# Epsilon on the adjacency's diagonal by GpSimd, and a reload of the diagonal blocks

**Profiler page.** How to read it: one execution, slowest core, us unless ns; L and a number is a source line. 1 busy time by engine, 2 the same in 40 slices (tenths; PEclk the granted TensorE clock), 3 DMA queues, 4 the chain that set the end, 5 groups by cost and what they waited for, 6 DMA issues and landing times.

```text
span 1179.4 us, 17354 instructions
## 1 busy us (share of the span) xinstructions
PE 1149.9 (98%) x5732; PEld 832.9 (71%) x5732; DVE 862.1 (73%) x2018; ACT 685.5 (58%) x1264; POOL 507.1 (43%) x518
## 2 busy tenths in 40 slices
PE   8889999999999999999999999999999999998997
PEld 6676777777677676776777777777767767676554
DVE  6968777788777787578785887777877768855545
ACT  6655664756547566475746666475654856544443
POOL 1523553246631466334642266324663146623332
PEclk9999999999999999999999999999999999999999
DMA  8136100251004510054001620026100340000000
GB/s 273 67 126 232 54 1 1 87 181 55 1 1 134 153 37 1 18 162 143 1 1 38 192 93 1 1 72 197 54 1 1 115 135 1 2 1 19 1 1 19
DMA packets 40056, 78.76 MB, mean 67 GB/s; under 512 B 4768, under 2 KB 23200, under 8 KB 39968
## 3 DMA queue, kind: packets, MB, share of 16 engines
q1 hardware_dynamic: 39824, 77.64, 20.7%
q10 hardware_dynamic: 144, 0.00, 0.0%
HBM read 73.44 MB, written 4.19 MB: 66 GB/s over the span
## 4 chain that ended last, share of the span: by engine, by line
PE 86%; DVE 7%; ACT 3%; issue 1%; POOL 1%; DMA 1%; SPq 0%; DVEq 0%; ACTq 0%
PE bank L862 20%; PE bank L680 10%; PE bank L684 9%; PE bank L681 9%; PE bank L688 8%; PE bank L729 7%; PE bank L719 7%; PE bank L724 7%; PE bank L698 1%; PE bank L764 1%; PE bank L761 1%; PE bank L762 1%; PE bank L799 1%; PE bank L796 1%; PE bank L795 1%
## 5 line engine op out<-in xcount | busy, mean ns | idle before, releaser
L1410 POOL TENSOR_TENSOR gru_work<-gru_work,h 128x512 f32<-128x512 f32 x80 | 105.8, 1323 | 314.7 <-ACT gru_work L1091 314.7
L1383 POOL TENSOR_TENSOR rstd<-vareps,neghalf 128x4 f32<-128x4 f32 (+1 forms) x90 | 93.3, 1037 | 199.7 <-DVE vareps L1164 198.7
L862 PE MATMUL bank<-edges,gn_hi 128*128 128x512 fp8e4 x640 | 165.1, 380 | 0.9 <-ACT gn_hi L1106 0.9
L862 PE MATMUL bank<-edges,gn_lo 128*128 128x512 fp8e4 x640 | 164.3, 379 | 0.0
L719 PE MATMUL bank<-adjT_hi,fn_hi 128*128 128x512 f32 x384 | 125.1, 407 | 1.2 <-ACT fn_hi L1007 0.7
L729 PE MATMUL bank<-adjT_lo,fn_hi 128*128 128x512 f32 x384 | 119.2, 391 | 0.7 <-DVE adjT_lo L1202 0.7
L724 PE MATMUL bank<-adjT_hi,fn_lo 128*128 128x512 f32 x384 | 119.1, 391 | 0.0
L862 PEld LDWEIGHTS bank<-edges,gn_lo 128*128 128x128 f16 x640 | 62.4, 98 | 75.8 <-DVE gn_lo L1280 1.2
L1418 POOL TENSOR_TENSOR h_lo<-h,h_hi 128x512 fp32r<-128x512 f32 x80 | 105.3, 1316 | 6.7
L680 PE MATMUL bank<-h_hi,w_hi 128*128 128x512 f32 x240 | 103.2, 430 | 2.9 <-DVE gru_work L1294 1.8
L862 PEld LDWEIGHTS bank<-edges,gn_hi 128*128 128x128 f16 x640 | 55.9, 98 | 69.2 <-issue 20.6
(11 more groups left out here) (151 smaller groups left out, 2657.8 us busy)
## 6 DMA issues: line engine op xcount, KB each, us to landing
adj_rows<-in_adj_dram SPq DMA_DIRECT2D x64, 512.0 KB, 3.6
adj_cols<-in_adjT_dram SPq DMA_DIRECT2D x58, 512.0 KB, 3.9
xb<-in_x_dram SPq DMA_DIRECT2D x16, 256.0 KB, 4.2
out_dram<-xb SPq DMA_DIRECT2D x16, 256.0 KB, 2.5
hid<-in_adjT_dram SPq DMA_DIRECT2D x2, 512.0 KB, 9.1
adj_rows<-in_adjT_dram SPq DMA_DIRECT2D x1, 512.0 KB, 6.4
sig_or_convT<-in_adjT_dram SPq DMA_DIRECT2D x1, 512.0 KB, 10.2
ca<-in_adjT_dram SPq DMA_DIRECT2D x1, 512.0 KB, 10.7
```

The source lines that it names most:

```text
L862: last = pe.matmul(P_S[c][:, :], piece[:, m, :], edges[:, g % 2, m, half(c)], start=(part == 0 and m == 0 and piece is gn_hi), stop=(part ...
L1383: pool.tensor_tensor(rstd[i][:, ts], vareps[i][:, ts], neghalf[:, ts], ALU.pow).then_inc(rstd_done[i], 1)
L1410: pool.tensor_tensor(z_t[:, c, :], z_t[:, c, :], h[:, half(c)], ALU.mult).then_inc(old_part_done, 1)
```

**Starting point.**

| | before |
|---|---|
| median of 3 runs | 1183.06 us |
| profiled execution, and its span | 1181.19 us, 1179.4 us |
| TensorE (PE) busy | 1149.9 us, 98% |
| VectorE (DVE) busy | 862.1 us, 73% |
| ScalarE (ACT) busy | 685.5 us, 58% |
| GpSimd (POOL) busy | 507.1 us, 43% |
| chain that ended last | PE 86%, DVE 7%, ACT 3% |

**Computes.**

```python
def L0(x, adjacency, epsilon, ...):            # x is relu(layernorm(x))
    agg = epsilon * x + jnp.einsum('bnm,bmd->bnd', adjacency, x)
    h = jax.nn.silu(_rmsnorm(agg @ W1 + b1, rms_weight))
    return h @ W2 + b2
def L1(x, adj, ...):
    h = layer_norm(x, ln_gamma, ln_beta)
    agg = jnp.einsum('bij,bjh->bih', adj, h)
    return x + jax.nn.relu(agg @ W_rel + b_rel + h @ W_root)
def L2(x, adj, weight, bias):
    return jnp.einsum('bnm,bmo->bno', adj, x @ weight) + bias
def L3(x, adj, mask, ...):                     # five steps of a gated unit
    A = (adj != 0).astype(x.dtype)
    for l in range(5):
        agg = jnp.einsum('bij,bid->bjd', A, h @ weight[l])
        h = _gru_cell(agg, h, w_ih, w_hh, b_ih, b_hh)
    return h * mask[..., None]
for layer in (L0, L1, L2, L3):
    x = x + layer(jnp.maximum(_layernorm(x), 0.0), adj, ...)
```

**Patch.** For graphs 1 to 7 the eight products with `eps_ident` are gone from TensorE's list. Instead GpSimd adds `eps_ident` (128x128) to the diagonal block inside each loaded column block in `adj_cols`, before ScalarE and VectorE split it; ScalarE now waits for that addition. Layers 1 and 2 need the diagonal without epsilon, so once the last block is split a further transfer brings the eight plain diagonal blocks (`adj_diag`, a new input prepared on the host, 128x1024 in all) into buffer 0 of `adj_cols`. After layer 0's gather ScalarE and VectorE split them into the diagonals of `adjT_hi` and `adjT_lo`, each with two instructions (seven blocks, then the last). Layer 1's gather waits for that, and the first column block of the next graph waits for the buffer. Graph 0 keeps the products with `eps_ident`. The lists of all engines are in a new order; the loads of the next graph's blocks now go up to block 7 in the list of one period.

```diff
 SP_ORDER = [
-    "-1 store 1, 1 cols 7, 2 x 0, 1 rows 4, 2 cols 0, 1 rows 5, 2 x 1, 1 rows 6, 1 rows 7",
-    "2 rows 0, 2 cols 1, 2 rows 1, 2 rows 2, 2 cols 2, 2 cols 3, 0 mask, 2 cols 4, 0 store 0",
-    "2 cols 5, 2 rows 3, 2 cols 6",
+    "1 diag, -1 store 1, 1 rows 4, 2 x 0, 2 x 1, 0 mask, 1 rows 5, 1 rows 6, 2 cols 0, 1 rows 7",
+    "2 cols 1, 2 rows 0, 2 cols 2, 2 cols 3, 2 cols 4, 2 rows 1, 2 cols 5, 2 rows 2, 2 cols 6",
+    "0 store 0, 2 rows 3, 2 cols 7",
 ]
 
 ...
 PE_ORDER = [
 ...
-    "1 conv 2 1, 1 convT 2 0, 0 hT 4 0, 0 in 4 1, 1 convT 2 1, 2 eps 0, 2 gather 0 0 0",
-    "2 gather 0 0 1, 2 eps 1, 2 gather 0 1 0, 0 hT 4 1, 1 h0T 0, 2 gather 0 1 1",
 ...
+    "0 z 4 1, 1 convT 2 1, 0 hT 4 0, 0 in 4 1, 2 gather 0 0 0, 2 gather 0 0 1, 2 gather 0 1 0",
+    "2 gather 0 1 1, 2 gather 0 0 2, 1 h0T 0, 0 hT 4 1",
 ...
 POOL_ORDER = [
-    "2 power 0 0, 0 split 0 1, 0 zh 0 0, 0 zh 0 1, 0 split 1 0, 1 rms 0, 1 silu 0, 1 silu 1",
-    "0 split 1 1, 1 rms 1, 1 silu 2, 1 silu 3, 0 zh 1 0, 1 rms 2, 1 silu 4, 0 zh 1 1, 0 split 2 0",
-    "1 silu 5, 1 rms 3, 1 silu 6, 1 power 1 0, 0 split 2 1, 1 silu 7, 2 power 0 1, 0 zh 2 0",
-    "0 zh 2 1, 0 split 3 0, 0 split 3 1, 1 power 1 1, 1 skip 0, 1 skip 1, 1 power 2 0",
-    "1 power 2 1, 0 zh 3 0, 0 zh 3 1, 0 split 4 0, 0 split 4 1, 1 power 3 0, 1 power 3 1",
-    "0 zh 4 0, 0 zh 4 1, 1 power 4 0, 1 power 4 1, 1 split 0 0",
+    "0 split 0 0, 1 adj 7, 0 split 0 1, 0 zh 0 0, 0 zh 0 1, 0 split 1 0, 2 adj 0, 1 rms 0",
+    "0 split 1 1, 1 silu 0, 1 rms 1, 1 silu 1, 2 power 0 0, 2 power 0 1, 1 silu 2, 1 silu 3",
+    "0 zh 1 0, 1 rms 2, 0 zh 1 1, 0 split 2 0, 1 silu 4, 1 rms 3, 1 silu 5, 1 silu 6, 0 split 2 1",
+    "1 silu 7, 1 power 1 0, 0 zh 2 0, 0 zh 2 1, 0 split 3 0, 0 split 3 1, 1 power 1 1, 2 adj 1",
+    "1 skip 0, 1 skip 1, 1 power 2 0, 0 zh 3 0, 1 power 2 1, 0 zh 3 1, 1 power 3 0, 1 power 3 1",
+    "0 split 4 0, 0 split 4 1, 2 adj 2, 2 adj 3, 0 zh 4 0, 2 adj 4, 2 adj 5, 0 zh 4 1",
+    "1 power 4 0, 2 adj 6, 1 power 4 1",
 ]
 
 ...
@@ -423,6 +423,20 @@
                       hid[:, 2:4, :].rearrange("p a n -> p (a n)"), sig_or_convT[:, :],
                       ca[:, :, :].rearrange("p t d -> p (t d)"), h[:, :]]
 
+        def column_block(f, m):
+            return first_cols[m] if f == 0 else adj_cols[:, m % 2, :]
+
+
+
+        def diagonal(tile):
+            flat = tile[:, :, :].rearrange("p m n -> p (m n)")
+            most = flat[:, 0:(KT - 1) * (N + P)].rearrange("p (m n) -> p m n", n=N + P)
+            return most[:, :, 0:P], tile[:, KT - 1, N - P:N].unsqueeze(1)
+
+        def diagonal_blocks():
+            blocks = adj_cols[:, 0, :].rearrange("p (m n) -> p m n", n=P)
+            return blocks[:, 0:KT - 1, :], blocks[:, KT - 1:KT, :]
+
         raw = gru_work[:, :, :, :].rearrange("p a c n -> p (a c n)")
 
         R_IH, R_L = 4 * H, 4 * H + G3
 ...
@@ -481,11 +495,13 @@
         cols_in = [sem(f"cols_in{i}", 16 * KT // 2) for i in range(2)]
         first_in = [sem(f"first_in{i}", 0) for i in range(KT)]
         rows_in = sem("rows_in", 16 * KT)
+        diag_in = sem("diag_in", 16, 0)
+        eps_added = sem("eps_added", KT, 0)
         x_in = [sem(f"x_in{i}", 16) for i in range(2)]
         mask_in = sem("mask_in", 16)
         out_stored = sem("out_stored", 32)
-        adj_hi_done = sem("adj_hi_done", KT)
-        adj_lo_done = sem("adj_lo_done", KT)
+        adj_hi_done = sem("adj_hi_done", KT + 1, KT)
+        adj_lo_done = sem("adj_lo_done", KT + 1, KT)
         edges_done = sem("edges_done", KT)
 
 
 ...
@@ -620,8 +636,14 @@
                 if f == 0:
                     sp.dma_start(first_cols[m], src).then_inc(first_in[m], 16)
                 else:
-                    sp.wait_ge(adj_lo_done, nth(adj_lo_done, f, m - 1))
+
+                    sp.wait_ge(adj_lo_done, nth(adj_lo_done, f, m - 1 if m > 0 else 0))
                     sp.dma_start(adj_cols[:, m % 2, :], src).then_inc(cols_in[m % 2], 16)
+
+            def load_diag(f):
+                sp.wait_ge(adj_lo_done, nth(adj_lo_done, f, KT - 1))
+                sp.dma_start(adj_cols[:, 0, :].rearrange("p (m n) -> p m n", n=P), adj_diag[f, :, :, :]
+                             ).then_inc(diag_in, 16)
 
             def load_rows(f, t):
                 if f == 0 and t == 0:
 ...
@@ -705,6 +727,11 @@
                     pe.wait_ge(fn_hi_done, k)
                 if layer == 0:
                     pe.wait_ge(adj_hi_done, nth(adj_hi_done, f, 2 * quarter + 2))
+                if f > 0 and layer == 0 and quarter == 0:
+                    pe.wait_ge(x3_done, nth(x3_done, f - 1, c + 1))
+                if layer == 1 and quarter == 0:
+
+                    pe.wait_ge(adj_lo_done, nth(adj_lo_done, f, KT if f == 0 else KT + 1))
                 if layer == 1 and quarter == 0 and c == 0:
                     if f == 0:
                         pe.wait_ge(x1_done, 4)
 ...
@@ -717,7 +744,7 @@
                 ms = range(quarter * KT // 4, (quarter + 1) * KT // 4)
                 for m in ms:
                     pe.matmul(P_F[c][:, :], fn_hi[:, m, :], adjT_hi[:, m, half(c)],
-                              start=(m == 0 and layer > 0), stop=False)
+                              start=(m == 0 and (f > 0 or layer > 0)), stop=False)
                 if ready:
                     pe.wait_ge(fn_lo_done, k)
                 for m in ms:
 ...
@@ -737,6 +764,8 @@
                 if t == 0:
                     pe.wait_ge(w_lo_done, 1)
                     pe.wait_ge(h_new, nth(h_new, f - 1, 2))
+                k = nth(ag_lo_done, f, 1 if t < TC else 2)
+                pe.wait_ge(ag_hi_done, k)
                 if f == 0:
                     pe.wait_ge(b1_ready, 2)
                     if t >= 4:
 ...
@@ -745,8 +774,6 @@
                         pe.wait_ge(ag_lo_done, 1)
                     pe.matmul(mlp1_bank(f, t)[:, :], share, b1_hi, start=True, stop=False)
                     pe.matmul(mlp1_bank(f, t)[:, :], share, b1_lo, start=False, stop=False)
-                k = nth(ag_lo_done, f, 1 if t < TC else 2)
-                pe.wait_ge(ag_hi_done, k)
                 if t == 1:
 
                     pe.wait_ge(ag_lo_done, k)
 ...
@@ -962,17 +989,22 @@
             def adj_hi(f, m):
                 if f == 0:
                     act.wait_ge(first_in[m], 16)
-                    act.activation(adjT_hi[:, m, :], first_cols[m], ACT.Copy
-                                   ).then_inc(adj_hi_done, 1)
-                    return
-                act.wait_ge(cols_in[m % 2], nth(cols_in[m % 2], f - 1, 16 * (m // 2 + 1)))
-                if m < TC:
+                else:
+                    act.wait_ge(eps_added, nth(eps_added, f, m + 1))
+                if f > 0 and m < TC:
                     act.wait_ge(half_gathered, nth(half_gathered, f, 0))
-                else:
+                elif f > 0:
                     for done in ag_done:
                         act.wait_ge(done, nth(done, f, 0))
-                act.activation(adjT_hi[:, m, :], adj_cols[:, m % 2, :], ACT.Copy
-                               ).then_inc(adj_hi_done, 1)
+                act.activation(adjT_hi[:, m, :], column_block(f, m), ACT.Copy).then_inc(adj_hi_done, 1)
+
+            def diag_hi(f):
+                act.wait_ge(diag_in, nth(diag_in, f, 16))
+                for done in ag_done:
+                    act.wait_ge(done, nth(done, f, 1))
+                for dst, src in zip(diagonal(adjT_hi), diagonal_blocks()):
+                    last = act.activation(dst, src, ACT.Copy)
+                last.then_inc(adj_hi_done, 1)
 
             def norm_apply(f, j, c):
 
 ...
@@ -1198,10 +1230,15 @@
 
             def adj_lo(f, m):
                 dve.wait_ge(adj_hi_done, nth(adj_hi_done, f, m + 1))
-                src = first_cols[m] if f == 0 else adj_cols[:, m % 2, :]
-                dve.tensor_tensor(adjT_lo[:, m, :], src,
+                dve.tensor_tensor(adjT_lo[:, m, :], column_block(f, m),
                                   adjT_hi[:, m, :].bitcast(F32), ALU.subtract
                                   ).then_inc(adj_lo_done, 1)
+
+            def diag_lo(f):
+                dve.wait_ge(adj_hi_done, nth(adj_hi_done, f, KT + 1))
+                for dst, src, hi in zip(diagonal(adjT_lo), diagonal_blocks(), diagonal(adjT_hi)):
+                    last = dve.tensor_tensor(dst, src, hi.bitcast(F32), ALU.subtract)
+                last.then_inc(adj_lo_done, 1)
 
             def agg_lo(f, layer, c):
                 dve.wait_ge(ag_hi_done, nth(ag_hi_done, f, 2 * layer + c + 1))
 ...
@@ -1390,6 +1427,13 @@
                 pool.tensor_tensor(nmr[i][:, ts], negmean[i][:, ts], rstd[i][:, ts], ALU.mult
                                    ).then_inc(nmr_done[i], 1)
 
+            def add_eps(f, m):
+
+                pool.wait_ge(cols_in[m % 2], nth(cols_in[m % 2], f - 1, 16 * (m // 2 + 1)))
+                pool.wait_ge(eps_done, 1)
+                block = adj_cols[:, m % 2, m * P:(m + 1) * P]
```

(15 more changed lines are left out.)

**Estimate beforehand.** The prediction took TensorE to bound the kernel where the change acts: 1183.1 us, less 15.4 us of removed products, plus 1 us taken back, gives 1168.7 us. It predicted 1168.5 us, range 1164.5 to 1173.5 us.

**Effect.** New time over old: 1.0026, so close to no change.

The changed kernel takes 1185.87 us (median of 20 runs, 1182.08 to 1192.22), the kernel before 1183.08 us in the runs beside it (1180.88 to 1186.26): a ratio of 1.0026, 95% interval 1.0015 to 1.0037. It is a little slower, where 1168.5 us and a gain of 1.2% had been forecast.

What follows compares the result with a forecast made beforehand.

Steps and rivals of the forecast that it cites:

- TensorE is busy for 145.88 of 146 us, so work taken from it shortens the path one for one.: Middle stretch: TensorE bounds the kernel, so removed work counts fully; small work on other engines is free unless TensorE waits.
- The size of the removed work, 15.4 us: TensorE, seven graphs: 112 dropped products with the scaled identity at 0.1375 us each save 15.4 us, 2.2 us per graph.
- The forecast of about 2 us per graph: Each of seven graphs: 2.2 us of TensorE products saved, with 0.1 to 0.2 us taken back.
- The new order, taken as free: Head and tail of the run: both were said to keep their length, so the sum holds no term for them.
- What was taken back, 1 us: Turn between periods: longer buffer round and GpSimd holding up gated steps cost 0.1 to 0.2 us per graph, about 1 us.
- The strongest rival of the prediction: In-order GpSimd stalls on late blocks, gather fed late: 3 us per graph, 21 us, about 1189 us; slower by over 0.2%: 0.03.
- 3.9 us that fit into idle time: Added 512 KB transfer per graph: one block takes 3.9 us to land, and all added work fits into idle time.

**Why the prediction was wrong.**

**The main cause.** The changed kernel loads the plain diagonal blocks, 512 KB per graph, directly ahead of the store of a finished graph (for five of the seven graphs). The store's buffer has to be free before the next x can be loaded, VectorE's list stands at the statistics of that x, and TensorE's gate products stand behind VectorE. With all work kept and this one transfer moved behind the store and the loads of x, the kernel took 1178.17 us for 1185.87 us. That is 7.7 us, and a ratio of 0.9963 (0.9950 to 0.9976) to the kernel before, where the change as made has 1.0026 (1.0015 to 1.0037). Without the reload it took 1178.01 us, so moving it gave back all that the reload cost. This place decides that the change is a loss and not a gain of 0.4%. It does not make up for the 1.2% that had been forecast: of the 17.4 us between forecast and measurement, 8.1 us are gain that the removed products did not bring (7.3 us for 15.4 us), and 3.4 us are the new order.

The Trainium skill, "DMA: Bandwidth & Descriptors", section "Issuing engines are not separate DMA queues", says that all transfers of a core end up on the same 16 DMA engines and interleave there. The traces agree: the wait from the store's issue to the load of x is 3.95 us with the diagonal blocks 1.64 us ahead of the store, and 2.39 us without them.

**TensorE is busy for 145.88 of 146 us, so work taken from it shortens the path one for one.** This step of the prediction failed first, and by itself it would have sunk the forecast: with 7.3 us in place of 15.4 us the sum gives 1176.8 us, above the range that ended at 1173.5 us. With the products left out of the old lists, and nothing put in their place, the kernel took 1182.38 us beside 1182.57 us. The busy share says that TensorE seldom waits; it does not say how late its operands are. At the turn between graphs VectorE delivered just in time. Before the change the second four products of a graph began 0.19 us after VectorE had read the bank out that they write (520.79 and 520.60 us), and TensorE came to the new state `h` 0.28 us after it was there (523.10 and 522.82 us). Without the products TensorE idled at that turn for 0.71 us until the bank was read out (six such waits, 4.1 us in all), and for 0.51 us until `h` was there. VectorE was busy for only 76% of the middle stretches, but at the turn it was the pace.

**The size of the removed work, 15.4 us.** It was the busy time per record, 0.1375 us, times 112. The starts of these records lie 0.108 us apart in the trace, which makes 12.1 us: a union of busy time counts the tail of the last record of each burst, in which the next products already run. Measured was 7.3 us in the new lists (1185.99 us with the products, 1178.64 us without) and nothing in the old ones. The new lists put more of the next graph's gather ahead of the wait for `h`, five parts where it was three. That this is what lets them use the freed time was not tried alone, but it fits the waits for `h`: in the new lists they stay at 7.1 us in 6 waits with and without the products, in the old ones they grow from 6.3 us in 6 to 9.1 us in 12.

The traces also tell where the time goes, by the start of a finished graph's last store, graph 0's and graph 4's, four periods apart (us):

| kernel | first `h` | store, graph 0 | store, graph 4 | one period |
|---|---|---|---|---|
| before | 121.58 | 245.85 | 806.88 | 140.3 |
| products left out, old lists | 121.22 | 245.12 | 806.37 | 140.3 |
| products kept, new lists | 125.16 | 250.97 | 810.68 | 139.9 |
| products left out, nothing in their place, new lists | 125.91 | 251.13 | 804.70 | 138.4 |
| the change as made | 125.83 | 250.69 | 808.31 | 139.4 |
| the change, load of the diagonal moved | 125.22 | 250.13 | 803.96 | 138.5 |

In the new lists a period without the products is 1.5 us shorter, close to the 1.7 us of their starts; of the rest of the 12.1 us most was lost in the head, where leaving them out brought nothing (the store of graph 0 starts at 251.13 and at 250.97 us). With the load moved a period is 1.8 us shorter than before the change. The forecast of about 2 us per graph was thus nearly met in the middle, once the load stood elsewhere; the head gave 4.3 us of it back.

**The new order, taken as free.** The old way in the new lists took 1185.99 us beside 1182.57 us: 3.4 us. The sum held the head and the end for unchanged, and the head is where it was lost: the first new state of graph 0 comes at 125.2 us in that run, and at 121.6 us before, while a period in the middle is 0.3 us shorter. Why the new lists are slower in the head step by step was not tried.

**What was taken back, 1 us.** The sum charged it to GpSimd: a longer round of the two buffers, and gated steps held up. No run shows such a cost: kernels with the additions (1178.01 us) and without them (1178.64 us) do not differ. The strongest rival of the prediction, too, named GpSimd. The cost that was there, 7.7 us, is that of the transfer, which the prediction counted only as 3.9 us that fit into idle time; what stood behind it in its list was left out.

**The account**, in medians: new order +3.4 us, products gone -7.3 us, additions and split about 0 (-0.6 and +0.2 us), the reload's place +7.7 us. This gives +3.4 us; +2.8 us was measured, in other runs of the kernel before (median 1183.08 us, and 1182.57 us and 1182.90 us beside these experiments).

**What stays open.** In the two profiled executions the moved load is worth 4.5 us of span, in the medians 7.7 us, and TensorE's waits that vanish with it add up to 3.1 us in the trace. The execution traced for the changed kernel was 3.4 us below its median, the one with the load moved was at its median; what the slower executions do was not seen. The changed kernel's times also spread more, 1182.08 to 1192.22 us, against 1177.39 to 1180.32 us with the load moved. Its mean granted clock of TensorE was 0.998 in the fastest run and 0.992 in the slowest, so stretches at the lower level (1.2 GHz) belong to that spread. Whether they came from the waits was not separated. The median of this clock is 0.995 in the runs of the changed kernel and 0.9965 in those with the load moved; 0.0015 of 1186 us is 1.8 us, so by this estimate up to about 1.8 of the 7.7 us came through the clock. In its profiled execution the clock fell once before the last 5 us, when TensorE had just idled (length, then PE, PEld, DVE, ACT, POOL busy, granted clock, DMA share, GB/s):

```profile
1060.00:1080.00 20.00, 18.11 (x87) 12.96 (x85) 11.44 (x30) 10.24 (x18) 3.78 (x4) 1.00 0.00 0
1080.00:1085.00 5.00, 3.05 (x10) 1.61 (x11) 2.51 (x9) 2.32 (x5) 2.37 (x4) 0.69 0.17 52
```

With the load moved it fell to 0.69 at this place too (1075 to 1080 us, TensorE busy for 2.7 of 5 us), and once more at 10 to 15 us.

**What to carry to other kernels.**

A busy share near 100% shows that an engine is seldom idle, not that its operands come early; before counting removed work as gained, look at what the next instruction on that engine waits for, and how long before its start that was ready. Cost an added transfer by what stands behind it in its queue, above all a store whose buffer the next load waits for: here the place of one entry in a list was worth 7.7 us and decided the sign of the change. Where a change comes with a new order, time the order with the old mechanism, and the mechanism with nothing in its place.

**What was not expected.**

An addition of 128x128 on GpSimd took 0.47 us at the median and 0.665 us on average, and 56 of them moved the time by nothing. The same additions, placed by hand into lists made for another way, held ScalarE up for 51.3 us in a kernel that took 6% longer; the work was the same, and the places of the steps and of some loads in the lists were not. And a change that looked like a loss held most of its forecast gain per graph in the middle: 1.8 us per period with the load moved, for about 2 us forecast.
